# Decoder layer: the down projection read by ScalarE and weighed by GpSimd in the loop, third norm's statistics placed later

## What was changed

In the five iterations of the loop function, ScalarE reads the down projection out of PSUM and multiplies by the row's scale; GpSimd multiplies the result by the output columns' scales in an instruction of its own (a semaphore, z3_weighed, joins it to the residual). ScalarE's two roundings of the hidden row of tile n move behind the table load and are spread among the readings of the projections, and the third norm's statistics of tile n - 1 move on VectorE from ahead of the gating to behind the new input scale. Outside the loop function nothing changes.

```diff
+            def read_down(n, b, t):            # ScalarE
+                act.wait_ge(down_done, n + 1)
+                wait(act, out_stored[t], b * 16)
+                nc.scalar.activation(z3[:, t, :], slot_ps[:, (t + NC) % 2, 0:D], ACT.Identity,
+                                     bias=zero_bias[:, :],
+                                     scale=hid_scale[:, t:t + 1]).then_inc(down_read, 1)
...
                 reciprocal(b + 1, 1)           # ScalarE's iteration
-                round_hidden(n, 0, 0)
-                round_hidden(n, 0, 1)
+                read_down(n - 1, b - 1, 1)
                 silu_tables()
                 read_projection(b + 2, 4)
+                round_hidden(n, 0, 0)
                 read_projection(b + 2, 5)
+                round_hidden(n, 0, 1)
                 silu(b, par, 1, [0])
                 split_states(b + 2)
...
                 read_inputs(b + 1, 1 - par)
+                read_down(n, b, 0)
...
+            def weigh_down(n, t):              # GpSimd
+                pool.wait_ge(down_read, n + 1)
+                nc.gpsimd.tensor_tensor(z3[:, t, :], z3[:, t, :], scale_rows[:, 2 * I:],
+                                        ALU.mult).then_inc(z3_weighed, 1)
+
             def residual_3(n, par, t):
                 pool.wait_ge(down_read, n + 1)
+                if not isinstance(n, int) or 0 < n <= TILES - 6:
+                    pool.wait_ge(z3_weighed, n)
...
                 newton(b + 1, 1)               # GpSimd's iteration
+                weigh_down(n - 1, 1)
                 residual_3(n - 1, 1 - par, 1)
...
                 rstd_1(b + 2)
+                weigh_down(n, 0)
...
                 recurrence(b + 2)              # VectorE's iteration
-                read_down(n - 1, b - 1, 1)
                 scale_products(b, 1, [0])
...
                 refine(b + 1, 1)
-                layer_norm_3(n - 1, 1)
                 gating(b + 2)
...
                 scale_2(b + 1, 1 - par)
+                layer_norm_3(n - 1, 1)
                 residual_1(b + 2, 0)
                 residual_1(b + 2, 1)
                 layer_norm_1(b + 2)
-                read_down(n, b, 0)
```

More of the change, by code:

```diff
@@ L344, in decoder_layer @@
         down_read = sem("down_read")
+        z3_weighed = sem("z3_weighed")
         z3_ready = sem("z3_ready")
```

## The computation

```python
# x, ctx: [8, 256, 512]; float32
x = layernorm(x + gated_scan(x))          # three projections, a scan over time, rms norm, Wo
x = layernorm(x + wkv(w, u, x, ctx))      # weighted averages over time
x = layernorm(x + ffn(x))                 # the part that the change acts on, with:

def ffn(x):                                # H = 512, I = 1408
    gate, up = split(einsum(q(x), q(w_gate_up)))
    h = silu(gate) * up
    return einsum(q(h), q(w_down))         # the "down projection"
# q: round each row to 127 steps of its largest magnitude
```

## The kernel as it stood

| What | Value |
|---|---|
| time, median of 3 | 418.21 us |
| the profiled execution: time, span | 415.5 us, 413.7 us |
| TensorE busy (granted clock of the span 0.978) | 370.7 us, 90% |
| VectorE busy | 362.6 us, 88% |
| ScalarE busy | 320.0 us, 77% |
| GpSimd busy | 223.8 us, 54% |
| VectorE reads the down projection (L1687), 16 times | 0.724 to 0.751 us each |
| ScalarE rounds a part of the hidden row (L971), 32 times | 0.966 us each |
| ScalarE reads a projection half from PSUM (L859, 128x512) | 0.69 us each |
| GpSimd adds the residual (L1305, 128x512) | 1.29 us each |

### Its profile

How to read it: one execution, slowest core, us unless ns; L and a number is a source line. 1 busy time by engine, 2 the same in 40 slices (tenths; PEclk the granted TensorE clock), 3 DMA queues, 4 the chain that set the end, 5 groups by cost and what they waited for, 6 DMA issues and landing times.

```text
span 413.7 us, 7886 instructions
## 1 busy us (share of the span) xinstructions
PE 370.7 (90%) x2756; PEld 290.6 (70%) x2778; DVE 362.6 (88%) x620; ACT 320.0 (77%) x422; POOL 223.8 (54%) x274
## 2 busy tenths in 40 slices
PE   7798899989898899999999999999999999386862
PEld 7797798769775778678776977697759774133331
DVE  3889899869767999999998999899989998997684
ACT  3688599597928989599959995999599967975671
POOL 1674564833435726674667546654676454745451
PEclk9999999999999999999999999999999999688997
DMA  7978356011200013000400040005000300000101
GB/s 255 370 259 325 102 194 242 0 52 27 103 1 2 0 58 122 2 26 27 153 1 27 3 177 2 25 0 177 0 25 0 128 0 25 25 1 2 51 27 52
DMA packets 12843, 31.75 MB, mean 77 GB/s; under 512 B 2038, under 2 KB 5132, under 8 KB 12812
## 3 DMA queue, kind: packets, MB, share of 16 engines
q1 hardware_dynamic: 12812, 31.35, 21.7%
HBM read 27.14 MB, written 4.21 MB: 76 GB/s over the span
## 4 chain that ended last, share of the span: by engine, by line
PE 50%; DVE 15%; ACT 13%; issue 10%; POOL 8%; DMA 2%; SPq 1%; POOLq 0%; DVEq 0%; ACTq 0%
PE proj_ps L506 29%; PE slot_ps L611 10%; PE slot_ps L646 5%; POOL ring L1300 2%; DMA ring<-w_gate_up_dram 2%; ACT L1013 2%; DVE hid_top L1654 2%; PE proj_ps L691 1%; DVE stats L1590 1%; PE slot_ps L631 1%; ACT xqT L955 1%; DVE num L1583 1%; DVE ring L1635 1%; ACT L1017 1%; ACT turn_ps L918 1%
## 5 line engine op out<-in xcount | busy, mean ns | idle before, releaser
L611 PE MATMUL slot_ps<-w1q,xqT 128*128 128x512 bf16 (+1 forms) x377 | 80.1, 362 | 5.7 <-ACT xqT L955 2.9
L1300 POOL TENSOR_TENSOR ring<-ring 128x512 f32<-128x512 f32 (+1 forms) x48 | 61.3, 1284 | 36.0 <-ACT ring L964 36.0
L611 PEld LDWEIGHTS slot_ps<-w1q,xqT 128*128 128x128 bf16 x384 | 35.9, 98 | 44.8 <-issue 3.5
L506 PE MATMUL proj_ps<-x_high,proj_high 128*128 128x256 f32 x384 | 64.8, 290 | 0.8 <-ACT proj_high L891 0.4
L506 PE MATMUL proj_ps<-x_low,proj_high 128*128 128x256 f32 x384 | 61.5, 282 | 0.0
L506 PE MATMUL proj_ps<-x_high,proj_low 128*128 128x256 f32 x384 | 61.5, 282 | 0.0
L506 PEld LDWEIGHTS proj_ps<-x_high,proj_high 128*128 128x128 f32 x384 | 53.1, 189 | 2.8 <-issue 0.7
L506 PEld LDWEIGHTS proj_ps<-x_high,proj_low 128*128 128x128 f32 x384 | 52.7, 188 | 0.0
L506 PEld LDWEIGHTS proj_ps<-x_low,proj_high 128*128 128x128 f32 x384 | 52.6, 188 | 0.0
L1275 POOL TENSOR_TENSOR den<-den,q_state 128x512 f32<-128x512 f32 x16 | 27.5, 1736 | 38.0 <-ACT q_state L924 38.0
L646 PE MATMUL slot_ps<-w2q,hqT 128*128 128x512 bf16 x161 | 42.1, 405 | 6.6 <-ACT hqT L978 5.8
(11 more groups left out here) (146 smaller groups left out, 809.8 us busy)
## 6 DMA issues: line engine op xcount, KB each, us to landing
ring<-w_gate_up_dram SPq DMA_DIRECT2D x11, 512.0 KB, 4.3
forget<-xT_dram SPq DMA_DIRECT2D x8, 512.0 KB, 3.6
x_sb<-x_dram SPq DMA_DIRECT2D x8, 512.0 KB, 3.6
c_sb<-cT_dram SPq DMA_DIRECT2D x8, 512.0 KB, 4.4
out_dram<-late SPq DMA_DIRECT2D x16, 256.0 KB, 2.1
late<-w_down_dram SPq DMA_DIRECT2D x2, 704.0 KB, 6.6
ring<-w_down_dram SPq DMA_DIRECT2D x2, 704.0 KB, 4.2
scale_rows<-scratch_dram SPq DMA_DIRECT2D x2, 704.0 KB, 5.9
```

Of the source, the lines that this page charges most:

```text
L506: last = nc.tensor.matmul(out, a, b, start=(i == 0), stop=(i == len(terms) - 1))
L611: last = nc.tensor.matmul(slot_ps[:, s, half * 512:half * 512 + width], xqT[:, par, d, t * P:(t + 1) * P], w1q[:, d, half * I + at:half * ...
L1300: nc.gpsimd.tensor_tensor(hid, hid, gate_buf[:, at:at + width], ALU.mult).then_inc(hid_ready, 1)
```

## Expected

TensorE was taken to set the pace in the steady loop, busy 246.08 of 254.20 us. To 418.2 us the prediction added 2.4, 0.7 and 0.8 us, giving 422.1 us, range 418.3 to 425.0.

## Timing with the edit

The kernel now needs 0.62% more time.

The changed kernel takes 419.79 us (median of 19 runs, 417.61 to 423.76); the kernel before, timed beside it, takes 417.83 us. The ratio is 1.0062 with a 95% interval of 1.0038 to 1.0087: the change makes the kernel 0.62% slower. The medians are 1.96 us apart; 0.62% of the time before is 2.6 us, and its interval goes from 1.6 to 3.6 us.

A forecast was written before the change was run, and what follows sets the result against it.

The forecast's parts named there:

- The first and largest term: ScalarE's second rounding ahead of the first silu delays high states and out projection: 0.5 us in five iterations, 2.4 us.
- The statistics ahead of the first residual: In the loop, the first norm's output comes 0.85 us later, using up 0.93 us slack: 0.15 us an iteration, 0.7 in all.
- GpSimd's low inputs: In the loop, GpSimd's added multiplication stands ahead of the low inputs; no separate size was given.
- The loss behind the loop: Behind the loop, TensorE no longer hides a chain through the first norm: 0.8 us once.
- VectorE's relief: In the loop, VectorE gains nothing where it counts: its gating waits for the sixth projection half, delivered at TensorE's pace.
- The rival way: VectorE's 7.5 us relief returns a quarter of TensorE's 8.1 us waits, ScalarE's order free: about 416.2 us; chance of faster 0.14.

## Looking back

### Why the prediction was right, and where its terms were off

The prediction was 422.1 us, slower, with a range of 418.3 to 425.0; measured were 419.79 us, 0.62% above the kernel before (0.38 to 0.87%). Direction, range and the place of the main cost were right. The first and largest term was more than twice too large for its place, over half of what was measured there came by a way that was not foreseen, and one term was not found in the trace. So the time fell within the range, but it is not made up as the sum has it.

Two names first. The gating is VectorE's product of the states and the gate. ScalarE rounds its result to the high states, VectorE makes the low states from what is left, and TensorE's out projection needs both. Each iteration, of which the loop function has five, is measured here in two stretches: from ScalarE's reading of the new input to the gating, and from the gating to the out projection.

- **The main cause is ScalarE's order, not the work that changed engines.** The change puts a rounding (0.91 us) between the reading of the sixth projection half and the first silu, ahead of the high states. With that order alone in the kernel before, the stretch from the gating to the out projection grew from 3.91 to 4.16 us and the five iterations by 1.21 us. In the changed kernel it grew to 4.19 us and the five iterations by 1.87 us, of which this stretch has 1.33. With the even tile's readings alone given to ScalarE and GpSimd, the five iterations took 213.91 us, against 214.04 before. These are differences of traces: the times of the two kernels, 1.0012 (0.9988 to 1.0036) and 1.0007 (0.9981 to 1.0032) of before, don't stand out from the noise.
- **The size of that term was overrated.** The prediction took 0.5 us an iteration, 2.4 us in all, by adding 0.97 for the rounding and 0.80 for the silu to the end of the reading. The part that stands there is the shorter one (0.91 us), and a ScalarE instruction starts about 0.1 us before the one ahead of it has ended: reading, rounding, silu and high states start at 247.39, 247.98, 248.79 and 249.50. So the high states are late by 0.13 us against the gating, not by 0.48.
- **A part of it was not foreseen.** The same rounding delays the silu, this delays a product of GpSimd that waits for the silu, and the product then runs beside VectorE's low states, which take 1.38 us instead of 1.23. With the silu put ahead of the rounding they took 1.23 us again, the five iterations were 0.76 us shorter and the kernel took 418.06 us (1.0020 of before, 0.9988 to 1.0052). The stretch to the out projection was then only 0.49 us longer than before over the five iterations, instead of 1.33: the 0.49 is what the forecast mechanism cost, the other 0.84 came by the silu's delay.
- **The statistics ahead of the first residual**, with ScalarE's reading and GpSimd's multiplication, were taken at 0.15 us an iteration: the first norm's output, 0.85 us later, was to use up its slack of 0.93. The size was right, in part by luck. The output came 0.89 us later against the reading of the new input, and the stretch from that reading to the gating grew by 0.16 us, 0.64 in all. But that wait shows only in the second and fourth iterations, where TensorE turned the output 0.17 and 0.32 us later. In the third and fifth it turned it within 0.02 us of the time before, and waited instead for GpSimd's low inputs (the rest of the projection's rounded input), which the prediction had named without a price: they ended 6.68 us after the reading instead of 4.60, and the first projection matmul started at 6.92 instead of 6.75. Here the work that changed engines has its share, since GpSimd's multiplication (1.27 us) stands ahead of them; alone it cost nothing, as the low inputs then ended at 5.77. How the 0.64 us divide between it and the statistics stays open. With the statistics behind the first norm the stretch stayed long, and the kernel took 422.14 us, because another product of GpSimd then crossed VectorE's new input scale (0.65 us instead of 0.17).
- **The loss behind the loop**, taken at 0.8 us once without a row for the size, is open. TensorE turns the last batch's first norm 4.73 us after the reading of the input instead of 3.83 (351.50 - 346.77 and 348.50 - 344.67), as forecast, but by the next reading of that kind the difference is 0.14 us (35.61 and 35.47), and from there to the end of the span the changed kernel is 0.24 us shorter (33.32 and 33.56). TensorE's granted clock differs in this part of the two traces (0.70 before and 0.88 after from 350 to 362 us), so they don't settle what the order costs there. The loop's 1.87 us is close to the 1.96 us between the medians and inside the interval of the difference, 1.6 to 3.6 us; whether anything is lost outside the loop is not shown.
- **That VectorE's relief is worth nothing** held: its gating waits for the sixth projection half in both kernels (0.23 us before; 1.62 us after, when it has more time to spare). The rival way, in which TensorE gets back a quarter of its waits, did not show in any run.

The slowing between VectorE and GpSimd is what the Trainium skill describes under "SBUF — State Buffer", section "SBUF: two separate sides": the two share a pair of ports, and in the cases listed there the instruction that starts first locks it for its whole length while the other is blocked. The runs agree for the input scale: GpSimd's product had started before it, and it ended within 0.02 us of the product. The low states overlapped the product by 0.29 us and grew by 0.15 only; here the measured figure stands, and the spans of GpSimd are rough.

### What to carry to other kernels

When one engine sets the pace, look up which instructions of the others it waits for at the handoffs, and check each reordering against those first: a filler of 0.9 us ahead of such an instruction cost 1.33 of the 1.87 us that the loop lost, though the engine it ran on was only 79% busy. Ask also what a later step releases: the delayed silu moved GpSimd's product beside a VectorE instruction on the chain. A delay that is harmless alone can use up the slack of a result together with another, as GpSimd's multiplication did with the low inputs. A repair has to be followed to the next handoff, since twice the delay taken from one place came up as a wait for GpSimd or beside it.

### What the runs showed that was not expected

- A VectorE instruction on two columns took 0.65 us beside GpSimd's product of 128x384, and 0.17 us otherwise; a GpSimd product of 128x512 took 1.62 us beside the gating, 1.29 otherwise.
- VectorE stands idle for 0.38 us, waiting for nothing that the profile shows, where the hardware loop goes from its first pass (iterations 2 and 3) to its second (4 and 5). Before, the wait for the down projection lay there, equally long in the iteration before it (0.37 us); with the reading gone the gap stands open in front of the maximum of the hidden row, once in the kernel. In that iteration TensorE's first projection matmul came 0.24 us later after the reading of the input than before the change (7.10 and 6.86), in the one before it 0.17 (6.92 and 6.75). That the jump back of the loop makes the gap is likely from its place, but no run shows it. The even tile's reading moved alone had the same gap at no cost, since VectorE came early enough: its first product started at 3.69 us after the reading instead of 4.34.
- The part of the kernel that loads and prepares weights, with the same instructions, ended at different times: the last reading of an input ahead of the loop function started at 130.62 to 133.56 us in the eight traces. Single spans are therefore no measure of a difference of 1 or 2 us in the loop; the starts within the loop are: the stretch from the gating to the out projection is 3.90 to 3.92 us in the mean in all four kernels that leave it alone or repair it.
